# Inverse roots, squares and one expert's weighing moved between ScalarE, VectorE and GpSimd behind the attention of an eight-core decoder

## The chip, the cores and the metric

The kernel runs on all 8 cores of one Trainium2 chip. Each core runs the same program on other data, and they don't wait for each other. The metric is the device time of the slowest core in microseconds (us).

## What is computed

Two decoder layers on x of 8 sequences with 256 tokens of 128 features. Every core owns one sequence and returns its output. The reference, cut to its last lines:

```python
x = x + rnn(_layernorm(x))                       # gated recurrence, 256 wide
x = x + attention(_layernorm(x), ctx, distances) # 16 heads, bias -log(distance) * |scale|
x = x + moe(_layernorm(x))                       # 8 experts, top 2, limited capacity, plus its input
x = x + linear_attention(_layernorm(x))          # 16 heads, gated state
x = x + mlstm(_layernorm(x), ctx)                # 4 heads of 32, each head's output normed
x = x + moe(_layernorm(x))                       # 8 experts, top 2, no limit
def _layernorm(x, axis=-1, eps=1e-05):
    return (x - m) / jnp.sqrt(v + eps)           # m, v: mean and variance of x
```

The mLSTM's head output h is divided by a normalizer and then normed: `hn = (h - mean) * jax.lax.rsqrt(var + NORM_EPS) * outnorm_weight`. The first expert block has a capacity that counts over all sequences. So each core must know the expert choices of the sequences ahead of its own. That is why every core computes the recurrence and the attention for all eight.

## The kernel before, in words

The sequences are worked off in eight slots, the own one first. In a slot, the recurrence (`rnn`), the projections (`proj`), the attention (`attention`, 16 units of two heads and 128 queries) and what becomes of it (`outcome`) run side by side, those of later slots ahead of time. A table of numbers gives each step a place in each engine's order: a step is a generator that yields a number, and `course` merges them by it. The engines meet only through semaphores. Every engine works strictly in its order.

For a slot other than the own, `outcome` on DVE divides the heads' router logits (`head_logit`, L1639), sums them over the heads (L1655), adds the part that doesn't come from the heads (`logit_x`, L1658), and then chooses: `choose_steps` compares each expert's logit with each other's, into `cmp_eq` (L1613, masked in L1617) and `cmp_gt` (L1614), adds the two (L1620) and counts (L1623). An expert is chosen when its count is below 2 (`sel_other`, L1664). The same steps serve the own choice of both expert blocks.

Behind the last slot comes a chain in which each engine waits for the others:

- `combine`: PE gets the last ranks (L1217), DVE cuts the gates by the capacity (`gate`, L1736). ACT weighs experts 0 to 2 in place (L848), PE adds them up with an identity product (L1224), while DVE adds experts 3 to 7 onto `x_e0` (L1744). DVE adds both to `x_mid` (L1748).
- `middle`: norm 3 and the linear attention, norm 4 and the mLSTM.
- `tail`: the head norm of the mLSTM. DVE copies the heads' weights (L1838) and values (L1839) out of PSUM bank 7, squares (L1843), sums (L1847), and makes the variance (L1852). GpSimd takes its power of -0.5 (L702). DVE multiplies by the norm weight (L1854) and by the root (L1857) and adds `x_lin` (L1858).
- `second_moe`: norm 5, the router (L1336), and the eight experts, products up (L1347), Gelu on ACT, products down (L1161).

A norm is `layer_norm` on DVE: statistics (L1394, L1398), then plus epsilon (L1400). GpSimd takes the power (`inverse_root`, L596), DVE writes `xn` (L1406), PE turns it (L930), ACT copies it out of PSUM (`turn_out`, L717).

In the gaps PE multiplies zeros, so as not to stand idle. These products stand in PE's order like any other (`keep_clock`, L925), with counts that are written out:

```python
def keep_clock(products, idle=6):
    for _ in range(products):
        nc.tensor.matmul(bank[idle][:, 0:S], idle_zeros[:, 0:P], idle_zeros[:], start=True, stop=True)
```

There are 8 ahead of the last ranks, 7 ahead of norm 3's turn, 6 ahead of norm 4's; in `tail` 4, a wait for the variance, and 8 more. A product of f32 shows as two matmuls in the trace.

ACT has its functions in table sets. The kernel loads them by name: `TANH_EXP` in the loop, `LN_EXP` at the end of the linear attention (L872), `GELU` ahead of the second expert block (L899).

## Time and profile before

| | us |
|---|---|
| median of three runs | 342.32 |
| lowest and highest of them | 341.32, 349.32 |
| the profiled execution's own time | 340.43 |
| its span, slowest core (core 7) | 338.7 |
| its span, fastest core (core 2) | 332.5 |
| busy in core 7's span: PE, DVE, ACT, GpSimd | 303.1, 232.6, 243.6, 69.5 |

The profile records one execution. The span goes from a core's first to its last instruction, and the execution's own time has what lies around it as well. A busy time says how long an engine had work, not that the end waited for it: PE's 303.1 us hold the products of zeros too.

### The profile page before, as it was taken

What the parts mean: (1) busy time and instruction counts of PE and PEld (TensorE: products, weight loads), DVE (VectorE), ACT (ScalarE), POOL (GpSimd) and SP (SyncE); (2) the same over time, 40 slices, a digit from 0 to 9 for tenths busy, and PEclk for the clock granted to TensorE, in tenths of its full rate; (3) what the DMA queues carried; (4) which work ended last, traced back from release to release, by engine and by line L of the source; (5) the groups of instructions that cost most, each with busy time, mean ns of one, the idle gap of its engine ahead of it and who ended that gap; (6) DMA issues with size and microseconds to landing.
All of it is one profiled execution on the core that took longest, in us unless ns stands there. A gap on an engine that the chain in (4) does not pass through costs nothing.

```text
span 338.7 us, 8409 instructions; the slowest of 8 cores (332.5 to 338.7 us)
## 1 busy us (share of the span) xinstructions
PE 303.1 (90%) x2821; PEld 251.2 (74%) x2821; DVE 232.6 (69%) x973; ACT 243.6 (72%) x560; POOL 69.5 (21%) x95
## 2 busy tenths in 40 slices
PE   1887778999899999999999989999978998979996
PEld 1676557777778887878888867789857785857995
DVE  3567767689979979989969968667528584542112
ACT  1784696999899999989989989888862321314541
POOL 4133232052241250250250140000000230220000
PEclk9999997999999999999999999999999999987999
DMA  7745159439248128416015115931120000000000
GB/s 188 242 136 138 32 137 276 134 105 198 60 120 208 33 66 184 114 56 149 3 46 135 26 38 140 273 95 37 63 63 2 0 0 2 0 0 2 2 2 15
DMA packets 27003, 29.83 MB, mean 88 GB/s; under 512 B 2984, under 2 KB 21808, under 8 KB 25968
## 3 DMA queue, kind: packets, MB, share of 16 engines
q1 hardware_dynamic: 26960, 29.29, 32.6%
q8 instruction: 23, 0.38, 0.5%
q14 instruction: 20, 0.16, 0.2%
HBM read 24.95 MB, written 4.33 MB: 86 GB/s over the span
## 4 chain that ended last, share of the span: by engine, by line
PE 65%; DVE 10%; ACT 7%; issue 7%; DMA 6%; SPq 2%; POOL 2%; DVEq 0%; POOLq 0%; ACTq 0%
PE bank L1076 12%; PE bank L1161 8%; PE bank L1098 8%; PE bank L1057 6%; PE bank L1347 5%; PE bank L938 4%; PE bank L1180 4%; DMA kr<-bounce_k 3%; ACT prob L801 2%; PE bank L947 2%; ACT pT L788 2%; PE bank L930 2%; PE bank L1131 2%; DMA rnn_pack<-in_rnn_pack 2%; PE bank L925 1%
## 5 line engine op out<-in xcount | busy, mean ns | idle before, releaser
L801 ACT ACTIVATE prob<-mix,mneg 128x256 f32<-128x256 f32 x256 | 120.3, 511 | 10.1 <-DVE mneg L1598 10.0
L1598 DVE CUSTOM_DVE_ANT_0 mix<-bank,nb 128x256 f32<-128x256 f32 x256 | 97.1, 418 | 20.6 <-PE bank L1057 19.0
L1076 PE MATMUL bank<-rnn_pack,prob 128*128 128x128 f32 x512 | 79.0, 277 | 3.9 <-ACT pT L788 3.7
L1076 PEld LDWEIGHTS bank<-rnn_pack,prob 128*128 128x128 f32 x512 | 58.4, 141 | 14.7 <-issue 6.4
L788 ACT COPY pT<-bank 128x512 f32<-128x512 f32 x112 | 64.9, 580 | 6.2 <-PE bank L1076 6.2
L1057 PE MATMUL bank<-kr,qr 72*128 72x256 bf16 x256 | 49.4, 274 | 6.2 <-DVE mneg L1598 3.5
L1098 PE MATMUL bank<-pT,v_pad 128*32 128x128 f32 x1024 | 35.2, 279 | 3.4 <-ACT pT L788 3.1
L1098 PEld LDWEIGHTS bank<-pT,v_pad 128*32 128x32 f32 x1024 | 26.9, 111 | 12.0 <-ACT pT L788 7.0
L1057 PEld LDWEIGHTS bank<-kr,qr 72*128 72x128 bf16 x256 | 23.4, 99 | 15.5 <-DVE mneg L1598 6.9
L1161 PE MATMUL bank<-w_down,hid 128*128 128x128 f32 x256 | 31.1, 275 | 0.0
L1161 PEld LDWEIGHTS bank<-w_down,hid 128*128 128x128 f32 x256 | 30.2, 192 | 0.4
L925 PE MATMUL bank<-idle_zeros 128*128 128x256 f32 x120 | 28.8, 385 | 1.0 <-ACT y_exp L848 1.0
L938 PE MATMUL bank<-n_rnn_xnT,rnn_pack 128*128 128x256 f32 x96 | 28.6, 411 | 1.1 <-ACT n_rnn_xnT L717 1.1
L925 PEld LDWEIGHTS bank<-idle_zeros 128*128 128x128 f32 x120 | 21.9, 190 | 4.2 <-ACT y_exp L848 1.1
L907 ACT ACTIVATE hid<-bank,later_pack 128x256 f32<-128x256 f32 x32 | 13.4, 471 | 14.5 <-PE bank L1347 14.3
L725 ACT ACTIVATE mix<-bank,b_rnn_half 128x256 f32<-128x256 f32 x48 | 20.8, 476 | 3.3 <-PE bank L938 3.3
L1598 DVE DVE_READ_ACCUMULATOR2_ANT mneg<- 128x1 f32 x256 | 21.2, 83 | 0.0
L938 PEld LDWEIGHTS bank<-n_rnn_xnT,rnn_pack 128*128 128x128 f32 x96 | 17.3, 206 | 3.8 <-ACT n_rnn_xnT L717 1.7
L1877 DVE SCALAR_TENSOR_TENSOR x_e<-bank,gate,x_e 128x128 f32<-128x128 f32 x16 | 4.9, 346 | 20.2 <-PE bank L1161 20.2
L1347 PE MATMUL bank<-n_moe_xnT,w_up 128*128 128x256 f32 x64 | 18.0, 435 | 0.0
L642 POOL TENSOR_TENSOR mix<-mix,qk_p 128x512 f32<-128x512 f32 x7 | 8.1, 1160 | 45.0 <-DVE qk_p L1571 45.0
L1180 PE MATMUL bank<-n_moe_xnT,w_up 128*128 128x256 f32 x64 | 16.6, 381 | 0.6 <-DVE hid L1729 0.6
(269 smaller groups left out, 433.4 us busy)
## 6 DMA issues: line engine op xcount, KB each, us to landing
w_up<-in_w_up SPq DMA_DIRECT2D x8, 512.0 KB, 7.3
w_down<-in_w_down SPq DMA_DIRECT2D x8, 512.0 KB, 8.5
qr<-bounce_q SPq DMA_DIRECT2D x18, 192.0 KB
kr<-bounce_k SPq DMA_DIRECT2D x18, 192.0 KB
nb<-in_dist SPq DMA_DIRECT2D x8, 256.0 KB, 5.0
bounce_k<-qk_p SPq DMA_DIRECT2D x8, 192.0 KB, 2.5
bounce_q<-qk_p SPq DMA_DIRECT2D x7, 192.0 KB, 2.2
kr<-bounce_k SPq DMA_DIRECT2D x12, 96.0 KB
```

Source lines behind the costliest of these rows:

```text
L725: ins = nc.scalar.activation(dst[:, e], gate_bank(k, g)[:, e * S:(e + 1) * S], ACT.Tanh, bias=b_rnn_half[:, g * EH + e:g * EH + e + 1], sc ...
L788: nc.scalar.copy(pT[:, unit % PT_RING], bank[TURN + unit % 2][:]).then_inc(pT_act.sem, 1)
L801: last = nc.scalar.activation(prob[:, unit % PROB_RING, j], sc[:, unit % SC_RING, j], ACT.Exp, scale=-1.0, bias=mneg[:, k % 2, col:col + 1])
L925: nc.tensor.matmul(bank[idle][:, 0:S], idle_zeros[:, 0:P], idle_zeros[:], start=True, stop=True)
L938: ins = nc.tensor.matmul(gate_bank(k, g)[:, half(e)], w_rnn[:, c * P:(c + 1) * P], n_rnn.xnT[:], start=True, stop=True)
L1057: last = nc.tensor.matmul(bank[SCORE + unit % 2][:, half(j)], qr[:, k % 2, h, tok(qt)], kr[:, k % 2, h, :], start=True, stop=True)
L1076: last = nc.tensor.transpose(bank[TURN + unit % 2][:, tok(NT * j + kt)], prob[:, unit % PROB_RING, j, tok(kt)], ident[:])
L1098: last = nc.tensor.matmul(bank[VALUE][g * GROUP:(g + 1) * GROUP, to:to + P], window, pT[:, unit % PT_RING, tok(NT * j + kt)], start=first, ...
L1161: last = nc.tensor.matmul(to[:, tok(n)], hid[:, e % HID_RING, c, tok(n)], w_down[:, e, c], start=(c == 0), stop=(c == FC - 1))
L1180: last = nc.tensor.matmul(moe_bank(e, bank[RNN])[:, half(c)], w_up[:, e, f:f + P], n_moe.xnT[:], start=True, stop=True)
L1347: last = nc.tensor.matmul(bank[2 * (e % 2) + c2][:, half(c)], w_up[:, e, f:f + P], n_moe.xnT[:], start=True, stop=True)
L1598: last = nc.vector.tensor_tensor_reduce(sc[:, unit % SC_RING, j], bank[SCORE + unit % 2][:, j * S:(j + 1) * S], nb[:, k, qt], 1.0, BIG, AL ...
```

## The change

What it does, by place:

- Norms 3, 4 and 5: the variance goes to ACT, which writes Ln(variance + epsilon) and then Exp of -0.5 times that. GpSimd's power and DVE's epsilon step are gone. The first three norms stay as they were. `combine` now loads `LN_EXP`, and `middle` loads `TANH_EXP` again behind norm 3's root.
- `tail`: ACT squares the head values out of PSUM bank 7, once DVE has copied the weights out of it. DVE no longer copies the values; it multiplies them out of PSUM by the norm weight. The root is Ln and Exp on ACT. The normalizer's lower bound is kept below 1e12.
- Each choice: the equal and the larger table lie side by side in one tile `cmp` and are counted together. The logits' own part is written as a 17th head into `head_logit`, which has a ring of three, and is summed with the heads.
- `combine`: GpSimd weighs expert 3, PE sums it with ACT's three, in the order 0, 1, 3, 2, and DVE adds experts 4 to 7.
- Room: `bo_rep` lies in a buffer of norm 5, `idle_zeros` has half its columns and is read twice, the late norms share their semaphores.

```diff
 
 
...
-        logit_x = sb("logit_x", [P, SLOTS, NT, NE])
...
-        cmp_gt = sb("cmp_gt", [P, NT, NE, NE])
-        cmp_eq = sb("cmp_eq", [P, NT, NE, NE])
+        cmp = sb("cmp", [P, NT, NE, 2, NE])
...
-        var_ready = [sig(f"var_ready{j}", 1) for j in range(6)]
...
+        var_ready = [sig(f"var_ready{j}", 1) for j in range(3)] + 3 * [sig("var_ready_late", 1)]
...
             def combine():
-                pass
+                pool.wait_ge(gates_cut.sem, 1)
+                pool.wait_ge(y_ready.sem, POOL_EXPERT + 1)
+                for n in range(NT):
+                    last = nc.gpsimd.tensor_scalar(y_exp[:, POOL_EXPERT, n], y_exp[:, POOL_EXPERT, n], gate[:, n, POOL_EXPERT:POOL_EXPERT + 1],
+                                                   None, ALU.mult)
+                last.then_inc(pool_weighed.sem, 1)
...
             def middle():
                 yield 0.0
-                inverse_root(3, 0)
...
-                yield 0.44
-                inverse_root(4, 0)
...
             def tail():
-                yield 0.0
-                pool.wait_ge(hvar_ready.sem, 1)
-                nc.gpsimd.tensor_tensor(mstat[:, 3], mstat[:, 2], mhalf[:], ALU.pow).then_inc(hrstd_ready.sem, 1)
+                yield from ()
...
             def second_moe():
-                inverse_root(5, 0)
+                pass
...
             act.preload_act_table_set(TANH_EXP)
+
+            def inverse_root(j):
+
+                b, n = norms[j], j - FIRST_LATE
+                act.wait_ge(var_ready[j].sem, n + 1)
+                nc.scalar.activation(b.ve[:], b.mv[:, :, 1], ACT.Ln, bias=norm_eps[:, 0:1]).then_inc(log_ready.sem, 1)
+                act.wait_ge(log_ready.sem, LOGS_AT[n])
+                nc.scalar.activation(b.rstd[:], b.ve[:], ACT.Exp, scale=-0.5).then_inc(rstd_ready[j].sem, 1)
...
             def combine():
+                act.preload_act_table_set(LN_EXP)
                 act.wait_ge(gates_cut.sem, 1)
...
             def middle():
                 k = 0
+                yield 0.0
+                inverse_root(3)
+                act.preload_act_table_set(TANH_EXP)
                 yield 0.03
-                turn_out(3, bank[7], k)
+                turn_out(3, bank[7], 0)
...
                 act.preload_act_table_set(LN_EXP)
+                yield 0.44
+                inverse_root(4)
                 yield 0.46
-                turn_out(4, bank[7], k)
+                turn_out(4, bank[7], 1)
...
 
             def tail():
-                yield from ()
+                yield 0.0
+                act.wait_ge(weights_read.sem, 1)
+                nc.scalar.activation(hsq, bank[7][:, 0:NT * MH * (MD + 1)].rearrange("p (g d) -> p g d", d=MD + 1)[:, :, 0:MD], ACT.Square
+                                     ).then_inc(h_squared.sem, 1)
+                yield 0.5
+                act.wait_ge(hvar_ready.sem, 1)
+                nc.scalar.activation(mstat[:, 3], mstat[:, 2], ACT.Ln).then_inc(log_ready.sem, 1)
+                act.wait_ge(log_ready.sem, 3)
+                nc.scalar.activation(mstat[:, 3], mstat[:, 3], ACT.Exp, scale=-0.5).then_inc(hrstd_ready.sem, 1)
 
             def second_moe():
-                turn_out(5, bank[7], 0)
+                inverse_root(5)
+                turn_out(5, bank[7], 2)
                 act.wait_ge(route_in[1].sem, 1)
                 nc.scalar.activation(ex[:], ex[:], ACT.Exp).then_inc(route_exp[1].sem, 1)
                 act.preload_act_table_set(GELU)
...
-                    nc.tensor.matmul(bank[idle][:, 0:S], idle_zeros[:, 0:P], idle_zeros[:], start=True, stop=True)
+                    nc.tensor.matmul(bank[idle][:, 0:S], idle_zeros[:], idle_zeros[:].unsqueeze(1).to_broadcast([P, NT, P]), start=True, stop=True)
 
             def turn(j, dst, k):
...
                 last.then_inc(rank_psum.sem, 1)
                 pe.wait_ge(expert_weighed.sem, 1)
                 keep_clock(1)
-                for e in range(ACT_EXPERTS):
-                    pe.wait_ge(expert_weighed.sem, e + 1)
+                for e in (0, 1, POOL_EXPERT, 2):
+                    if e == POOL_EXPERT:
+                        pe.wait_ge(pool_weighed.sem, 1)
+                    else:
+                        pe.wait_ge(expert_weighed.sem, e + 1)
                     last = nc.tensor.matmul(bank[PROJ][:, 0:S], ident[:], y_exp[:, e].rearrange("p n d -> p (n d)"),
                                             start=e == 0, stop=e == ACT_EXPERTS - 1)
...
                     last = nc.vector.bn_aggr(b.mv[:, n], b.stats[:, n])
+                if j >= FIRST_LATE:
+                    last.then_inc(var_ready[j].sem, 1)
+                    return
                 link(last)
                 nc.vector.tensor_scalar(b.ve[:], b.mv[:, :, 1], 1e-5, None, ALU.add).then_inc(var_ready[j].sem, 1)
...
-                    last = nc.vector.scalar_tensor_tensor(logit_x[:, k, n], bank[PROJ][:, n * NE:(n + 1) * NE], n_att.std[:, n:n + 1],
+                    last = nc.vector.scalar_tensor_tensor(head_logit[:, k % HEAD_LOGITS, n, H], bank[PROJ][:, n * NE:(n + 1) * NE], n_att.std[:, n:n + 1],
...
-                done = mark(nc.vector.tensor_tensor(cmp_eq[:], other, mine, ALU.is_equal))
-                nc.vector.tensor_tensor(cmp_gt[:], other, mine, ALU.is_gt)
+                same, larger = cmp[:, :, :, 0], cmp[:, :, :, 1]
+                done = mark(nc.vector.tensor_tensor(same, other, mine, ALU.is_equal))
+                nc.vector.tensor_tensor(larger, other, mine, ALU.is_gt)
                 yield place(0.48)
                 after(done)
-                done = mark(nc.vector.tensor_tensor(cmp_eq[:], cmp_eq[:], lower[:].unsqueeze(1).to_broadcast([P, NT, NE, NE]), ALU.mult))
+                done = mark(nc.vector.tensor_tensor(same, same, lower[:].unsqueeze(1).to_broadcast([P, NT, NE, NE]), ALU.mult))
                 yield place(0.71)
                 after(done)
-                done = mark(nc.vector.tensor_tensor(cmp_gt[:], cmp_gt[:], cmp_eq[:], ALU.add))
-                yield place(0.04)
-                after(done)
-                done = mark(nc.vector.tensor_reduce(cnt[:], cmp_gt[:], AX_X, ALU.add))
+                done = mark(nc.vector.tensor_reduce(cnt[:], cmp[:].rearrange("p n e t o -> p n e (t o)"), AX_X, ALU.add))
                 yield place(0.33)
                 after(done)
...
-                scaled = attn if k == 0 else head_logit
-                ins = nc.vector.tensor_tensor(scaled[:], by_head[:, :, :, 0:HD], rsum[:].unsqueeze(3).to_broadcast([P, NT, H, HD]), ALU.mult)
...
-                done = mark(nc.vector.tensor_reduce(logit[:], head_logit[:].rearrange("p n h e -> p n e h"), AX_X, ALU.add))
+                dve.wait_ge(lx_ready.sem, k)
+                done = mark(nc.vector.tensor_reduce(logit[:], head_logit[:, k % HEAD_LOGITS].rearrange("p n h e -> p n e h"), AX_X, ALU.add))
                 yield out_at(k, 0.75)
-                after(done)
-                done = mark(nc.vector.tensor_tensor(logit[:], logit[:], logit_x[:, k], ALU.add))
-                yield out_at(k, 0.47)
                 after(done)
                 yield from choose_steps(lambda step: out_at(k, 0.14 + step))
...
-                for e in range(ACT_EXPERTS, NE):
+                for e in range(POOL_EXPERT + 1, NE):
                     for n in range(NT):
-                        if e > ACT_EXPERTS:
+                        if e > POOL_EXPERT + 1:
                             after(added[n])
...
-                nc.vector.tensor_scalar(efm[:], efm[:], 1e-6, None, ALU.add).then_inc(efm_room.sem, 1)
+                nc.vector.tensor_scalar(efm[:], efm[:], 1e-6, 1e12, ALU.add, ALU.min).then_inc(efm_room.sem, 1)
...
-                weight = mark(nc.vector.tensor_copy(nrm_g, hb[:, :, MD]))
-                copied = mark(nc.vector.tensor_copy(hc, hb[:, :, 0:MD]))
-                after(weight)
-                size = mark(nc.vector.scalar_tensor_tensor(nrm[:], nrm[:], -1.0, nrm[:], ALU.mult, ALU.max))
-                after(copied)
-                squares = mark(nc.vector.tensor_tensor(hsq, hc, hc, ALU.mult))
-                after(size)
-                bounded = mark(nc.vector.scalar_tensor_tensor(nrm[:], nrm[:], 1e-6, efm[:], ALU.add, ALU.max))
-                after(squares)
+                values = bank[7][:, 0:NG * (MD + 1)].rearrange("p (n h d) -> p n h d", n=NT, h=MH)[:, :, :, 0:MD]
+                by_weight = onw[:].rearrange("p (h d) -> p h d", h=MH).unsqueeze(1).to_broadcast([P, NT, MH, MD])
+                nc.vector.tensor_copy(nrm_g, hb[:, :, MD]).then_inc(weights_read.sem, 1)
+                dve.wait_ge(weights_read.sem, 1)
+                link(nc.vector.scalar_tensor_tensor(nrm[:], nrm[:], -1.0, nrm[:], ALU.mult, ALU.max))
+                link(nc.vector.scalar_tensor_tensor(nrm[:], nrm[:], 1e-6, efm[:], ALU.add, ALU.max))
+                floor = mark(nc.vector.scalar_tensor_tensor(rn_g, nrm_g, 1e-6, nrm_g, ALU.mult, ALU.mult))
+                dve.wait_ge(h_squared.sem, 1)
                 summed = mark(nc.vector.tensor_reduce(mstat[:, 1], hsq, AX_X, ALU.add))
-                after(bounded)
-                floor = mark(nc.vector.scalar_tensor_tensor(rn_g, nrm_g, 1e-6, nrm_g, ALU.mult, ALU.mult))
+                after(floor)
                 after(summed)
-                after(floor)
                 nc.vector.scalar_tensor_tensor(mstat[:, 2], mstat[:, 1], 1.0 / MD, rn_g, ALU.mult, ALU.add).then_inc(hvar_ready.sem, 1)
-                hc_t = hc.rearrange("p (n h) d -> p n (h d)", n=NT)
-                link(nc.vector.tensor_tensor(hc_t, hc_t, onw[:].unsqueeze(1).to_broadcast([P, NT, D]), ALU.mult))
+                link(nc.vector.tensor_tensor(hc.rearrange("p (n h) d -> p n h d", n=NT), values, by_weight, ALU.mult))
                 yield 0.5
                 dve.wait_ge(hrstd_ready.sem, hrstd_ready.at(k, 1))
                 link(nc.vector.tensor_tensor(hn, hc, per_head(mstat[:, 3]), ALU.mult))
                 link(nc.vector.tensor_tensor(x_e1[:], hn.rearrange("p (n h) d -> p n (h d)", n=NT), x_lin[:], ALU.add))
```

On ACT, the place is from the copy of the last slot's values (`value`) to the linear attention. `ve` and `rstd` are the logarithm and the root of a norm. Before:

```order
L817 COPY value<-bank 128x512
L848 ACTIVATE y_exp<-y_exp,gate 128x128 x6
L717 COPY n_rnn_xnT<-bank 128x256
L858 ACTIVATE mix<-mix 128x256 x2
L860 COPY mix<-bank 128x256
```

and now:

```order
L832 COPY value<-bank 128x512
L860 ACT_TABLE_LOAD
L864 ACTIVATE y_exp<-y_exp,gate 128x128 x6
L726 ACTIVATE n_rnn_ve<-n_rnn_mv,norm_eps 128x2
L728 ACTIVATE n_rnn_rstd<-n_rnn_ve 128x2
L871 ACT_TABLE_LOAD
L732 COPY n_rnn_xnT<-bank 128x256
L877 ACTIVATE mix<-mix 128x256 x2
```

A table load has come ahead of the weighing, and Ln, Exp and a second table load between the weighing and the copy of norm 3's turned tile.

On PE, the place is the combine up to norm 3's turn. `y_exp` are the weighed experts. Before:

```order
L925 MATMUL bank<-idle_zeros 128x256 x8
L1217 MATMUL bank<-sel_other,counting 128x16 x2
L925 MATMUL bank<-idle_zeros 128x256
L1224 MATMUL bank<-y_exp,rnn_pack 128x256 x3
L925 MATMUL bank<-idle_zeros 128x256 x7
L930 MATMUL bank<-rnn_pack,n_rnn_xn 128x128 x2
```

and now:

```order
L955 MATMUL bank<-idle_zeros 128x256 x8
L1247 MATMUL bank<-sel_other,counting 128x16 x2
L955 MATMUL bank<-idle_zeros 128x256
L1257 MATMUL bank<-y_exp,rnn_pack 128x256 x4
L955 MATMUL bank<-idle_zeros 128x256 x7
L960 MATMUL bank<-rnn_pack,n_rnn_xn 128x128 x2
```

One product of 128x256 more stands between the ranks and the products of zeros.

On DVE, the place is from the last head of the mLSTM to norm 5. `mix` holds the values, squares and results, `mstat` the sums and the variance. Before:

```order
L1838 COPY nrm<-bank 128x8
L1839 COPY mix<-bank 128x256
L1841 SCALAR_TENSOR_TENSOR nrm<-nrm 128x8
L1843 TENSOR_TENSOR mix<-mix 128x256
L1845 SCALAR_TENSOR_TENSOR nrm<-nrm,efm 128x8
L1847 TENSOR_REDUCE mstat<-mix 128x8
L1849 SCALAR_TENSOR_TENSOR rn<-nrm 128x8
L1852 SCALAR_TENSOR_TENSOR mstat<-mstat,rn 128x8
L1854 TENSOR_TENSOR mix<-mix,later_pack 128x256
L1857 TENSOR_TENSOR mix<-mix,mstat 128x256
L1858 TENSOR_TENSOR x_e<-mix,x_lin 128x256
L1394 BN_STATS n_moe_stats<-x_e 128x6 x2
```

and now:

```order
L1871 COPY nrm<-bank 128x8
L1873 SCALAR_TENSOR_TENSOR nrm<-nrm 128x8
L1874 SCALAR_TENSOR_TENSOR nrm<-nrm,efm 128x8
L1875 SCALAR_TENSOR_TENSOR rn<-nrm 128x8
L1877 TENSOR_REDUCE mstat<-mix 128x8
L1880 SCALAR_TENSOR_TENSOR mstat<-mstat,rn 128x8
L1881 TENSOR_TENSOR mix<-bank,later_pack 128x256
L1884 TENSOR_TENSOR mix<-mix,mstat 128x256
L1885 TENSOR_TENSOR x_e<-mix,x_lin 128x256
L1427 BN_STATS n_moe_stats<-x_e 128x6 x2
```

The copy of the values and the squaring are gone, the three small steps stand together ahead of the sum, and the product with the norm weight reads the bank.

## Rows read from the trace of the kernel before

**Rows 1.** The cores view: span and mean granted TensorE clock.
```profile
core 1: 338.6 us, clock 0.980
...
core 7: 338.7 us, clock 0.985
```

**Rows 2.** Chain of waits, core 7: start us, us, what, at the second expert block.
```profile
301.89 1.02 PE bank L1336 x4
302.91 6.48 PE bank L1347 x16
```

**Rows 3.** Chain of waits, core 1, the same place.
```profile
305.06 0.61 PE bank L1336 x4
305.67 3.56 PE bank L1347 x16
```

**Rows 4.** Windows of 1 us, core 7: busy by engine, granted clock (PEclk), DMA.
```profile
302.00:303.00 1.00, 1.00 (x5) 1.00 (x6) 0.05 (x1) 0.00 (x0) 0.00 (x0) 0.50 0.00 0
```

**Rows 5.** Timeline, core 7, last choice and combine: start us, us, engine line.
```profile
254.22 3.70 PE L925 MATMUL bank<-idle_zeros 128*128 128x256 f32 x16
...
257.52 0.23 DVE L1664 TENSOR_SCALAR sel_other<-cnt,att_pack 128x16 bf16<-128x16 f32 x1
...
257.81 0.21 PE L1217 MATMUL bank<-sel_other,counting 128*128 128x16 bf16 x2
...
258.26 1.86 ACT L848 ACTIVATE y_exp<-y_exp,gate 128x128 f32<-128x128 f32 x6 [5.00 <-DVE gate L1736]
258.26 2.71 DVE L1744 SCALAR_TENSOR_TENSOR x_e<-y_exp,gate,x_e 128x128 f32<-128x128 f32 x10
...
259.55 1.46 PE L1224 MATMUL bank<-y_exp,rnn_pack 128*128 128x256 f32 x6
...
261.11 0.42 DVE L1748 TENSOR_TENSOR x_mid<-bank,x_e 128x256 f32<-128x256 f32 x1
```

**Rows 6.** Timeline, core 7, the norm behind the combine.
```profile
260.84 3.19 PE L925 MATMUL bank<-idle_zeros 128*128 128x256 f32 x14
...
262.20 0.25 DVE L1398 BATCH_NORM_AGGREGATE n_rnn_mv<-n_rnn_stats 128x2 f32<-128x6 f32 x2
...
263.49 0.62 DVE L1406 TENSOR_SCALAR n_rnn_xn<-x_mid,n_rnn_mv,n_rnn_rstd 128x128 f32<-128x128 f32 x2 [0.83 <-POOL n_rnn_rstd L596]
...
264.64 0.37 ACT L717 COPY n_rnn_xnT<-bank 128x256 f32<-128x256 f32 x1 [4.51 <-PE bank L930]
```

**Rows 7.** Timeline, core 7, the linear attention's end and the second norm.
```profile
272.41 1.28 ACT L872 ACT_TABLE_LOAD   x1
...
280.84 0.61 DVE L1406 TENSOR_SCALAR n_rnn_xn<-x_lin,n_rnn_mv,n_rnn_rstd 128x128 f32<-128x128 f32 x2 [0.82 <-POOL n_rnn_rstd L596]
...
288.65 0.21 ACT L884 ACTIVATE efm<-uT 128x8 f32<-128x8 f32 x1 [3.73 <-DVE uT L1812]
```

**Rows 8.** Timeline, core 7, from the last head to the last norm.
```profile
293.63 5.74 PE L925 MATMUL bank<-idle_zeros 128*128 128x256 f32 x24
293.83 0.17 DVE L1838 COPY nrm<-bank 128x8 f32<-128x8 f32 x1 [1.11 <-PE bank L1319]
...
294.82 0.42 DVE L1847 TENSOR_REDUCE mstat<-mix 128x8 f32<-128x256 f32 x1
...
295.42 0.17 DVE L1852 SCALAR_TENSOR_TENSOR mstat<-mstat,rn 128x8 f32<-128x8 f32 x1
...
297.52 0.43 DVE L1857 TENSOR_TENSOR mix<-mix,mstat 128x256 f32<-128x256 f32 x1 [1.60 <-POOL mstat L702]
...
300.34 0.60 DVE L1406 TENSOR_SCALAR n_moe_xn<-x_e,n_moe_mv,n_moe_rstd 128x128 f32<-128x128 f32 x2 [0.81 <-POOL n_moe_rstd L596]
...
300.99 0.44 PE L930 MATMUL bank<-rnn_pack,n_moe_xn 128*128 128x128 f32 x2 [1.63 <-DVE n_moe_xn L1406]
```

**Rows 9.** Groups of GpSimd, core 7: count | busy us, mean ns | idle before.
```profile
L648 POOL TENSOR_SCALAR nb<-nb,dscale_abs 128x512 f32<-128x512 f32 x7 | 11.0, 1572 | 0.0
```

**Rows 10.** Waits of PE, core 1, 58 to 252 us: total, times, longest.
```profile
PE bank L1057 <- DVE mneg L1598: 1.7, 4, 0.7
```

57 lines of the change are left out of this document (34 added, 23 removed).

## The prediction

> **What bounds the kernel now.** I read the cores view first. Core 7 ends last in the profiled execution, core 1 only 0.1 us before it [rows 1]. The reader is to see that they are late for different reasons. The chain of waits of both ends in the same stage, the second expert block, and its first step is the sixteen up products of experts 0 and 1: 6.48 us on core 7, 3.56 us on core 1 [rows 2, 3]. The windows say why: on core 7 the granted clock there is 0.50 (1.2 GHz, the lower level) [rows 4]. On core 1 the same products come 2.8 us later (305.67 against 302.91) at more than half the price, so it lost its time before that.
>
> Then I read the timeline from the last choice on, because only one engine at a time is on the path there. Between weighing and norms the chain goes DVE, GpSimd, DVE, PE, ACT, and PE fills its gaps with products of zeros (keep_clock). These products are in program order, so PE can't take up real work before they are through. That decides what a saving on DVE is worth, and I compare each with it.
>
> **The change, part by part.** Times are of core 7.
>
> *Last choice.* DVE drops the addition of the logits' own part (an operation this small takes about 0.17, as the copy of 128x8 does [rows 8], with its link 0.21) and the addition of the two comparison tables (128x128 values; one such product of the combine takes 0.27, ten of them 2.71 [rows 5], with its link 0.32). The count now sums 256 values: 0.42 as in the sum of 128x256 [rows 8], 0.13 to 0.15 more than one 128x128 step. The sum over heads grows by a seventeenth, 0.04. Net 0.36 per choice. Behind the last slot PE has 16 zero passes from 254.22 on; a pass is issued every 0.217 (six passes of weighing take 1.46, a single one 0.38 of it [rows 5]), so they let PE go at 257.69. Its next product, the rank, starts at 257.81, when the choice ends at 257.75 [rows 5]. So of 0.36 only 0.12 can count: the cover is PE's own filler.
>
> *Combine.* DVE adds four experts instead of five: 10 products in 2.71 become 8, the last ending 0.53 earlier, at 260.4. But PE sums four weighed experts instead of three, 8 passes instead of 6, from 259.55 on: +0.43. Before, DVE ended at 260.97 and PE at 261.01, and x_mid started at 261.11 [rows 5]; both were just in time, and PE is now alone late. ACT has weighed its third expert by 260.12, well ahead of its passes (now 260.84). GpSimd weighs expert 3 with a factor per partition. The nearest row is 1.57 for 128x512 with such a factor [rows 9]: between 0.39 (in proportion) and 1.57 (no shorter) for one of the two products. I take 0.5, nearer to the proportional end, since most of such a row is columns: done by 259.2, PE needs it at 260.3. At the upper end it is done at 261.3 and costs 1.0. Net for x_mid: -0.12 + 0.43, start 261.42.
>
> *Norm behind the combine.* From the end of the statistics (262.45) to xn (263.49) it takes 1.04 now: epsilon on DVE, power on GpSimd, two handovers [rows 6]. Instead ACT does Ln and Exp on 128x2: each 0.21 as in the 128x8 exponential [rows 7], with three hops of 0.02 to 0.03 some 0.50, which saves 0.53. The statistics now end at 262.77, so xn starts at 263.27 and PE could turn it at 263.93. But PE sits behind 14 zero passes; they start after the sum's 8 passes (259.43 + 8 x 0.217 = 261.17) and end at 264.20. And ACT must load the tanh table between Exp and its copy of the turned tile: 1.28 [rows 7], from 263.26 to 264.54. PE turns in 0.44, so the copy starts at 264.68; before it was 264.64 [rows 6]. Combine and first norm together: +0.04, nothing. The new load of the log table ahead of the weighing lies in five idle microseconds of ACT [rows 5], and costs nothing.
>
> *Second norm.* Same chain; the log table is there already. DVE waited 0.82 [rows 7]; with the epsilon step and the handover 1.01 become 0.50. -0.51, and the zero passes there end at about 280.9, before the earliest turn (281.0).
>
> *Behind the heads.* Now DVE goes copy, copy, square, sum: the last head's weight is copied at 293.83 and the variance is out at 295.59 [rows 8]. After: the weight's copy to 294.00, then ACT squares 128x256 out of PSUM. The nearest rows are 0.37 (a copy of as much out of PSUM [rows 6]) and 0.62 (two of ACT's six 128x128 products with a factor, 1.86 in all [rows 5]); I take 0.47, nearer to the row that reads PSUM. It ends at 294.50, while DVE does three small linked steps until 294.6. The sum starts at 294.56, the variance is out at 295.20: 0.39 saved. From there to the scaling it took 1.93 (GpSimd's power of 128x8); with Ln and Exp 0.50, 1.43 saved. The weight product (0.42, now out of PSUM) ends at 295.6, before 295.7. The last norm saves 0.50 (DVE waited 0.81 [rows 8]). Together 2.32, xn starts at 298.02, and PE could turn at 298.68. PE's 24 zero passes no longer have a wait in their middle: 293.60 + 24 x 0.217 = 298.81. The turn moves from 300.99 to 298.81, **-2.18**. The bounds, if the square or a logarithm costs 0.25 more each: -1.6.
>
> *Attention loop.* Six inner choices free 0.36 each on DVE, 2.2 us. PE waited for DVE's scores only 1.7 us in 194 [rows 10]. So the gain lies between 1.7 and, since the order of small steps shifts, -0.3; I take 0.1. The renamed buffers, shared semaphores and the halved zero tile add no step that waits.
>
> **Sum** on this execution: +0.04 - 0.51 - 2.18 - 0.1 = -2.75. Core 1, which kept its clock, goes from 338.6 to 335.85. Core 7's turn comes right behind its zero passes, where there was a gap of 1.63 [rows 8]. The clock had fallen just behind that gap, so I expect the fall to go with it: 6.48 - 3.56 = 2.9 more for core 7, and 0.4 for the router products ahead (1.02 against 0.61 [rows 2, 3]). Core 1 is then last, and with the 1.73 outside the span (340.43 - 338.7) this execution would be at 337.6. The median of the three runs, 342.32, is 1.9 above the profiled one. An execution in which a core as late as core 1 also had the fall would be up to 3.3 longer (those 2.9 and 0.4), so part of the 1.9 is probably this fall, which then goes too. I carry 1.1 of it: **338.7 us**.
>
> **Rivals.**
> *A, the fall moves to a late core.* All stages behind the combine shift by 0.5 to 2.8 us, and cores of one execution differ in whether the fall hits them [rows 1, 4]. For it: PE still has short gaps around each turn. Against: the longest of them is gone. If core 1 now has it, 338.6 - 2.75 + 3.3 + 1.73 = 340.9: **slower** than the 340.4 of before. It decides from 2.75 us of lost clock on.
> *B, the table switch costs more than its row.* If ACT needs as much again as the load itself shows before it does its next copy, it is ready at 263.26 + 2.56 = 265.82 instead of 264.68: +1.14, 339.8. Against it: the load's row stands alone, with no other stall beside it on ACT. The Trainium skill (ScalarE: Activation LUTs, What ACT_TABLE_LOAD costs) counts a drain of some 1380 ns beside the load's 1283; by that page the copy would start at about 265.9, 1.2 late.
> *C, GpSimd starves.* DVE's eight products, with two SBUF operands, run without a break until 260.3. If GpSimd can't get at SBUF beside them, its two products end at 261.4, PE's last four passes follow, x_mid starts at 262.5: +1.1, 339.8. For it: nothing in the trace has these two kinds side by side. Against it: seven GpSimd products have a mean of 1.57 [rows 9] in a loop where DVE is nearly always busy, though it reads PSUM there. The Trainium skill (SBUF — State Buffer, SBUF: two separate sides) calls the port pair of VectorE and GpSimd an exclusive lock when VectorE has two SBUF inputs; by that rule C is what happens at worst, or single waits of one DVE product each, which the slack of 1.1 hides.
> *D, DVE's freed time counts in the loop.* All 1.7 of the wait goes: 337.1.
> *E, the fall was in most executions of before on a late core.* Then it all goes from the median: 342.32 - 2.75 - 3.3 = 336.3.
>
> **How the numbers follow.** My forecast 0.48, A 0.12, B 0.08, C 0.07, D 0.10, E 0.15. From the terms' good ends (-2.18, -0.53, -0.12, -1.7) to the bad ones (-1.6, -0.3, +1.2, +0.3) the sum runs from -4.5 to -0.4, 335.9 to 340.0 for the profiled execution; the median may lie up to 1.9 above. Range 335.8 to 341.6. Faster by over 2% (below 335.5; 2% is about what a measurement of this kernel tells from no change) needs E with D: 0.11. Slower by over 2% needs several falls: 0.02. Within: 0.87.
>
> **What would show it.** In the new profile: x_mid starts about 3.7 behind the rank product (now 3.30), right after PE's last summing pass, with DVE idle before it; the gap between the statistics and xn is 0.5 in all three norms; a table load of 1.28 ends 0.1 before the first norm's copy; GpSimd's two products take about 0.5 each; from the last head's product to the turn it is 5.0 us instead of 7.2, with zero passes right up to it; the sixteen up products take 3.56 on every core. The prediction is wrong if x_mid is later than that, if a gap follows the table load, or if the up products are at clock 0.50 on the last core.

## The result, and the profile after

Over twelve runs each, the kernel before has a median of 341.85 us and the changed one 338.72 us (335.77 to 349.8). The ratio is 0.9894, with a 95% interval of 0.9865 to 0.9924: about 1.1% faster. It compares only the fast runs of both kernels, since in some executions one core or a whole die runs for long at the lower clock, whatever the kernel. The profiled execution took 340.69 us, with a span of 338.6 on core 5.

The combine first, in the timeline of the changed kernel's core 5 (start us, us, engine line, idle before and its releaser):

```profile
260.02 3.70 PE L955 MATMUL bank<-idle_zeros 128*128 128x256 f32 x16
...
262.94 0.23 DVE L1696 TENSOR_SCALAR sel_other<-cnt,att_pack 128x16 bf16<-128x16 f32 x1
...
263.55 0.20 PE L1247 MATMUL bank<-sel_other,counting 128*128 128x16 bf16 x2
...
264.00 1.87 ACT L864 ACTIVATE y_exp<-y_exp,gate 128x128 f32<-128x128 f32 x6 [3.65 <-DVE gate L1768]
264.00 2.42 DVE L1776 SCALAR_TENSOR_TENSOR x_e<-y_exp,gate,x_e 128x128 f32<-128x128 f32 x8
264.07 1.39 POOL L682 TENSOR_SCALAR y_exp<-y_exp,gate 128x128 f32<-128x128 f32 x2 [10.49 <-DVE gate L1768]
...
265.28 1.89 PE L1257 MATMUL bank<-y_exp,rnn_pack 128*128 128x256 f32 x8
...
267.28 0.43 DVE L1780 TENSOR_TENSOR x_mid<-bank,x_e 128x256 f32<-128x256 f32 x1 [0.87 <-PE bank L1257]
```

Against [rows 5]: the choice ends at 263.17, but the rank product (L1247) starts at 263.55, when the 16 passes of zeros, begun at 260.02, are through. That is 3.53 behind the first pass, where it was 3.59. PE then sums in 8 passes instead of 6, and x_mid starts 3.73 behind the rank product instead of 3.30. DVE waited 0.87 for it: its part of the work was done long before.

The norm behind it, same view:

```profile
268.37 0.25 DVE L1431 BATCH_NORM_AGGREGATE n_rnn_mv<-n_rnn_stats 128x2 f32<-128x6 f32 x2
268.65 0.30 ACT L726 ACTIVATE n_rnn_ve<-n_rnn_mv,norm_eps 128x2 f32<-128x2 f32 x1 [2.78 <-DVE n_rnn_mv L1431]
268.98 0.20 ACT L728 ACTIVATE n_rnn_rstd<-n_rnn_ve 128x2 f32<-128x2 f32 x1
269.21 1.28 ACT L871 ACT_TABLE_LOAD   x1
269.22 0.60 DVE L1442 TENSOR_SCALAR n_rnn_xn<-x_mid,n_rnn_mv,n_rnn_rstd 128x128 f32<-128x128 f32 x2 [0.60 <-ACT n_rnn_rstd L728]
...
270.03 0.38 PE L960 MATMUL bank<-rnn_pack,n_rnn_xn 128*128 128x128 f32 x2
270.50 0.37 ACT L732 COPY n_rnn_xnT<-bank 128x256 f32<-128x256 f32 x1
```

Against [rows 6]: statistics to xn take 0.60 (268.62 to 269.22) instead of 1.04. PE's turn ends at 270.41, and the copy starts at 270.50, right where the table load ends (270.49). Nothing else stands between the load and the copy. A second cost beside the load, as rival B had it, would be a gap here, and there is none. The Trainium skill (ScalarE: Activation LUTs, What ACT_TABLE_LOAD costs) has the load at about 1283 ns, as here, and a drain of some 1380 ns with each switch; this trace shows no such drain: ACT's Exp ends 0.03 ahead of the load and the copy starts 0.01 behind it.

From the last head on, same view:

```profile
299.09 5.43 PE L955 MATMUL bank<-idle_zeros 128*128 128x256 f32 x24
299.30 0.17 DVE L1871 COPY nrm<-bank 128x8 f32<-128x8 f32 x1 [1.10 <-PE bank L1352]
299.50 0.39 ACT L916 ACTIVATE mix<-bank 128x256 f32<-128x256 f32 x1 [2.54 <-DVE nrm L1871]
...
299.90 0.17 DVE L1875 SCALAR_TENSOR_TENSOR rn<-nrm 128x8 f32<-128x8 f32 x1
299.99 0.41 DVE L1877 TENSOR_REDUCE mstat<-mix 128x8 f32<-128x256 f32 x1
300.50 0.17 DVE L1880 SCALAR_TENSOR_TENSOR mstat<-mstat,rn 128x8 f32<-128x8 f32 x1
...
300.70 0.21 ACT L920 ACTIVATE mstat<-mstat 128x8 f32<-128x8 f32 x1 [0.82 <-DVE mstat L1880]
300.94 0.21 ACT L922 ACTIVATE mstat<-mstat 128x8 f32<-128x8 f32 x1
301.25 0.42 DVE L1884 TENSOR_TENSOR mix<-mix,mstat 128x256 f32<-128x256 f32 x1 [0.25 <-ACT mstat L922]
...
303.08 0.30 ACT L726 ACTIVATE n_moe_ve<-n_moe_mv,norm_eps 128x2 f32<-128x2 f32 x1 [1.93 <-DVE n_moe_mv L1431]
...
303.65 0.60 DVE L1442 TENSOR_SCALAR n_moe_xn<-x_e,n_moe_mv,n_moe_rstd 128x128 f32<-128x128 f32 x2 [0.60 <-ACT n_moe_rstd L728]
...
304.36 0.39 PE L960 MATMUL bank<-rnn_pack,n_moe_xn 128*128 128x128 f32 x2
304.79 0.37 ACT L732 COPY n_moe_xnT<-bank 128x256 f32<-128x256 f32 x1 [1.17 <-PE bank L960]
...
305.68 3.70 PE L1380 MATMUL bank<-n_moe_xnT,w_up 128*128 128x256 f32 x16
```

Against [rows 8]: from the first small copy (L1871) to the turn it takes 5.06 instead of 7.16. PE multiplies zeros right up to the turn, and the sixteen up products (L1380) run at full clock.

They did so on all eight cores. To compare kernels core by core, I took the distances between fixed starting points of each core's timeline. Within one kernel the cores agree to 0.02 us in each stage of a few us (to 0.04 over the 45 us of the last row), unless the clock falls:

| from ... to ..., us | before | changed |
|---|---|---|
| rank product to x_mid | 3.30 | 3.73 |
| rank product to norm 3's copy | 6.83 | 6.94 |
| norm 3's copy to norm 4's copy | 17.34 | 16.92 |
| norm 4's copy to the head norm's first step | 11.85 | 11.85 |
| head norm's first step to norm 5's copy | 7.64 | 5.49, on cores 1 and 7 7.16 |
| first to last of the sixteen up products | 3.54, on cores 3, 5, 7 5.2 to 6.5 | 3.54 on all |
| rank product to PE's turn of the last gates, clock held | 48.08 | 45.62 |

So the stages gave 2.46 us, and 0.06 more ahead of the rank product. The line with 7.16 is new. The chain of waits of the changed kernel's core 7, and a window of it:

```profile
295.90 6.95 PE bank L955 x24
302.85 0.23 PE bank L960 x2
```

```profile
296.00:297.00 1.00, 1.00 (x4) 0.75 (x4) 0.90 (x5) 0.38 (x1) 0.00 (x0) 0.50 0.00 0
```

On this core the clock fell to 0.50 just as PE began its 24 passes of zeros. They took 6.95 instead of 5.3, and PE could not take up the turn before they were through. Cores 0 and 2 of the kernel before had the same fall at the same place. The timeline of core 2:

```profile
290.91 7.11 PE L925 MATMUL bank<-idle_zeros 128*128 128x256 f32 x24
...
292.95 1.75 POOL L702 TENSOR_TENSOR mstat<-mstat,mhalf 128x8 f32<-128x8 f32 x1 [3.61 <-DVE mstat L1852]
...
298.28 0.44 PE L930 MATMUL bank<-rnn_pack,n_moe_xn 128*128 128x128 f32 x2 [0.25 <-DVE n_moe_xn L1406]
```

Its passes took 7.11, yet the turn had to wait for xn anyway (its idle time ends with DVE's L1406), so the fall cost nothing. GpSimd's slow power had covered it. The change took that cover away, and such a core gets 0.8 us from the stages (48.08 to 47.30) instead of 2.5.

### The profile page after: what moved, and what is told of

It is laid out like the page before. It is cut to its first block, busy times and chain, and to the rows that moved or that the text cites. A ratio compares the mean times of both kernels' runs of the same rounds, so it can differ in the third digit from the quotient of the medians.

```text
span 338.6 us, 8401 instructions; the slowest of 8 cores (332.2 to 338.6 us)
## 1 busy us (share of the span) xinstructions
PE 303.4 (90%) x2823; PEld 252.1 (74%) x2823; DVE 229.4 (68%) x950; ACT 249.1 (74%) x571; POOL 66.7 (20%) x94
## 4 chain that ended last, share of the span: by engine, by line
PE 67%; DVE 11%; ACT 9%; issue 8%; DMA 3%; SPq 1%; POOL 0%; DVEq 0%; ACTq 0%; POOLq 0%
PE bank L1106 13%; PE bank L1128 9%; PE bank L1191 9%; PE bank L1087 6%; PE bank L968 5%; PE bank L1380 4%; PE bank L1210 4%; PE bank L955 3%; ACT prob L816 3%; ACT pT L803 2%; DVE mix L1634 2%; PE bank L1161 2%; PE bank L977 2%; PE bank L960 2%; DMA rnn_pack<-in_rnn_pack 1%
## 5 line engine op out<-in xcount | busy, mean ns | idle before, releaser
L1106 PE MATMUL bank<-rnn_pack,prob 128*128 128x128 f32 x512 | 80.4, 280 | 3.9 <-ACT pT L803 3.8
L1106 PEld LDWEIGHTS bank<-rnn_pack,prob 128*128 128x128 f32 x512 | 59.8, 144 | 15.3 <-issue 6.8
L1087 PE MATMUL bank<-kr,qr 72*128 72x256 bf16 x256 | 50.1, 279 | 8.6 <-DVE mneg L1634 3.4
L968 PE MATMUL bank<-n_rnn_xnT,rnn_pack 128*128 128x256 f32 x96 | 30.0, 426 | 1.1 <-ACT n_rnn_xnT L732 1.1
L968 PEld LDWEIGHTS bank<-n_rnn_xnT,rnn_pack 128*128 128x128 f32 x96 | 18.0, 214 | 4.0 <-ACT n_rnn_xnT L732 1.7
L1210 PE MATMUL bank<-n_moe_xnT,w_up 128*128 128x256 f32 x64 | 16.6, 381 | 0.2 <-DVE hid L1761 0.2
L1617 DVE COPY pT<-bank 128x512 f32<-128x512 f32 x16 | 11.0, 689 | 8.2 <-PE bank L1106 8.2
```

The source lines that it names most:

```text
L968: ins = nc.tensor.matmul(gate_bank(k, g)[:, half(e)], w_rnn[:, c * P:(c + 1) * P], n_rnn.xnT[:], start=True, stop=True)
L1087: last = nc.tensor.matmul(bank[SCORE + unit % 2][:, half(j)], qr[:, k % 2, h, tok(qt)], kr[:, k % 2, h, :], start=True, stop=True)
L1106: last = nc.tensor.transpose(bank[TURN + unit % 2][:, tok(NT * j + kt)], prob[:, unit % PROB_RING, j, tok(kt)], ident[:])
L1210: last = nc.tensor.matmul(moe_bank(e, bank[RNN])[:, half(c)], w_up[:, e, f:f + P], n_moe.xnT[:], start=True, stop=True)
```

## The experiments

Each kernel was timed beside the kernel before on the same chip, in five rounds where a ratio is given. The intervals of these short series reach 0.3 to 0.9% to either side; the distances between starting points decide most questions.

**Without GpSimd's expert.** GpSimd's combine() is left empty, and PE and DVE take the experts as before.

```diff
             def combine():
-                pool.wait_ge(gates_cut.sem, 1)
...
-                last.then_inc(pool_weighed.sem, 1)
+                pass
...
-                for e in (0, 1, POOL_EXPERT, 2):
...
+                for e in range(ACT_EXPERTS):
...
-                for e in range(POOL_EXPERT + 1, NE):
+                for e in range(ACT_EXPERTS, NE):
...
```

> The changed kernel, but expert 3 is weighed and added by DVE as before; GpSimd has no part in the combine, PE sums three experts. Theory (PE's own passes set the start of x_mid, GpSimd's help buys nothing): PE has 6 passes instead of 8, so x_mid starts 3.30 us behind the rank product instead of 3.73, and norm 3's copy on ACT starts 6.5 instead of 6.95 behind it; the kernel gains 0.4 us on the changed one, ratio to before about 0.988. Rival (DVE is the one that is late without GpSimd's help): x_mid stays at 3.7 or later and the time is that of the changed kernel, 0.989, or worse.

Measured: x_mid 3.30 behind the rank product, norm 3's copy 6.51, on all eight cores; ratio 0.9933 (0.9893 to 0.9973). The timeline of core 4:

```profile
264.01 2.73 DVE L1768 SCALAR_TENSOR_TENSOR x_e<-y_exp,gate,x_e 128x128 f32<-128x128 f32 x10
...
265.29 1.46 PE L1249 MATMUL bank<-y_exp,rnn_pack 128*128 128x256 f32 x6
...
266.86 0.42 DVE L1772 TENSOR_TENSOR x_mid<-bank,x_e 128x256 f32<-128x256 f32 x1
```

DVE's ten products end at 266.74 and PE's six passes at 266.75: both just in time, as before. GpSimd's help took nothing from the end and added two passes on PE, 0.43 us. The ratio can't tell 0.4 us from nothing, and is on the worse side of the 0.988 foretold; the distances settle it.

**Norm 3's root on GpSimd again.** GpSimd's `middle` gets its call back (the first lines of the diff), ACT's loses it, both table loads go with it, and DVE adds the epsilon again. The counts of the semaphore `log_ready` change with it.

```diff
             def middle():
                 yield 0.0
+                inverse_root(3, 0)
...
-                act.preload_act_table_set(LN_EXP)
...
-                inverse_root(3)
-                act.preload_act_table_set(TANH_EXP)
...
-                if j >= FIRST_LATE:
+                if j > FIRST_LATE:
```

> The changed kernel, but norm 3 takes its root on GpSimd as before (epsilon on DVE, power on GpSimd), and ACT loads neither the log table ahead of the weighing nor the tanh table behind it. Theory (Ln and Exp on ACT are worth 0.4 here, and the table load of 1.28 only just doesn't show): norm 3's copy starts about 7.35 us behind the rank product instead of 6.95, 0.4 us slower than the changed kernel. Rival (the table load sets the start of the copy, so that the logarithm is no gain here): the copy starts at 6.9 or earlier, same time or better.

Measured: norm 3's copy 7.25 behind the rank product (changed kernel 6.94); ratio 0.9954 (0.9915 to 0.9992). The logarithm is worth 0.31 here, less than its 0.44 on the way to xn: in the changed kernel the copy waits for the load of the tanh table (above), and the last run below, with the load behind the copy and one product of zeros less, gets 0.15 of it back.

**The kernel before, with 11 products of zeros instead of 8 behind the variance.**

```diff
                 pe.wait_ge(hvar_ready.sem, 1)
-                keep_clock(8)
+                keep_clock(11)
```

> The kernel before, with 11 products of zeros instead of 8 behind the head norm's variance, so that PE has no gap of 1.6 us ahead of norm 5's turn. Nothing else changes. Theory (the gap brings on the half clock at the up products): the sixteen up products of experts 0 and 1 take 3.56 us on all eight cores, where they took 5.2 to 6.5 on three of eight; the time is 0.3 to 1.5 us below before, ratio 0.996 to 0.999. Rival (the clock falls for another reason, or the fall is not on the last core in most executions): some cores still take over 5 us, or none does and the time is that of before within 0.1%.

Measured: up products 3.54 on all eight cores, but norm 5's copy 8.46 instead of 7.63 behind the first step on six of them; ratio 0.9992 (0.9952 to 1.0031). From the chain of waits of core 2:

```profile
298.67 8.24 PE bank L925 x30
306.91 0.23 PE bank L930 x2
...
308.20 3.56 PE bank L1347 x16
```

With the gap filled, no core has the fall at the up products. That is thin by itself: six of the eight had their fall among the zeros just before, and in the kernel before neither core with that fall had a second one. Only cores 0 and 1 put the theory to the test. The fall among the zeros was on six cores now instead of two, but this isn't the edit's doing, since each of these falls begins ahead of the first product that was added; what the edit does is to make it cost 0.83. Of the time, the rival's second half came out: that of before. And three cores of the kernel before (1, 4 and 6) kept their clock behind the same gap; the timeline of core 1:

```profile
304.16 0.44 PE L930 MATMUL bank<-rnn_pack,n_moe_xn 128*128 128x128 f32 x2 [1.63 <-DVE n_moe_xn L1406]
```

Its up products took 3.56 [rows 3]. So the gap can bring the fall, and doesn't always.

**The changed kernel without these 8.**

```diff
                 pe.wait_ge(hvar_ready.sem, 1)
-                keep_clock(8)
```

> The changed kernel without the 8 products of zeros behind the head norm's variance: PE is through with the first four after 1.7 us and then stands idle for about 3.3 us until norm 5's turn. Theory (an unbroken PE is what keeps the clock at the up products; the passes also delay the turn by some 0.1): the turn comes 0.1 earlier, but on three or more of eight cores the up products of experts 0 and 1 take over 5 us instead of 3.56, and the time is 1 to 3 us above the changed kernel's, ratio 0.992 to 0.999. Rival (the shorter chain alone makes the gain): up products 3.56 on all cores and ratio 0.989.

Measured: up products 5.2 to 5.7 on cores 0 to 3, and nowhere 3.54; ratio 0.9991 (0.9959 to 1.0022). PE was idle for 3.3 us ahead of the turn, 1.9 and 2.2 on the two cores whose clock fell among the four products that were left. The copy behind the turn came 0.1 to 0.3 later instead of earlier: on most cores PE had the lower clock by then. A second from the windows of core 4, behind the idle stretch:

```profile
297.00:298.00 1.00, 0.00 (x0) 0.00 (x0) 0.93 (x4) 0.00 (x0) 0.00 (x0) 1.00 0.00 0
...
302.00:303.00 1.00, 1.00 (x3) 0.82 (x4) 0.93 (x6) 0.43 (x2) 0.00 (x0) 0.50 0.00 0
```

The shorter chain alone, without the zeros beside it, gives nothing that can be measured.

**6 products of zeros instead of 8 ahead of the last ranks.**

```diff
             def combine():
-                keep_clock(8)
+                keep_clock(6)
```

> The changed kernel with 6 instead of 8 products of zeros ahead of the last slot's ranks. Theory (in the changed kernel PE's own passes, not the choice, set the start of the rank product): the passes end 2.6 us after they begin, the choice at 3.15, and the rank product starts 3.2 behind the first pass instead of 3.53; all that follows keeps its distances, so 0.33 us are gained up to the second expert block. Rival (the choice was already the last to arrive): 3.53 as before.

Measured, in the timeline of core 0:

```profile
258.54 2.84 PE L955 MATMUL bank<-idle_zeros 128*128 128x256 f32 x12
...
261.46 0.23 DVE L1696 TENSOR_SCALAR sel_other<-cnt,att_pack 128x16 bf16<-128x16 f32 x1
261.75 0.11 PEld L1247 LDWEIGHTS bank<-sel_other,counting 128*128 128x128 bf16 x2 [0.78 <-DVE sel_other L1696]
```

The rank product starts 3.21 behind the first pass, and now PE waits for the choice (L1696). All later distances are unchanged. The choice's shorter chain had been hidden by PE's own passes.

**The head norm's root on GpSimd again.**

```diff
-        mhalf = sb("mhalf", [P, NT])
+        mhalf = sb("mhalf", [P, NT * MH])
...
+                pool.wait_ge(hvar_ready.sem, 1)
+                nc.gpsimd.tensor_tensor(mstat[:, 3], mstat[:, 2], mhalf[:], ALU.pow).then_inc(hrstd_ready.sem, 1)
...
-                nc.scalar.activation(mstat[:, 3], mstat[:, 2], ACT.Ln).then_inc(log_ready.sem, 1)
-                act.wait_ge(log_ready.sem, 3)
-                nc.scalar.activation(mstat[:, 3], mstat[:, 3], ACT.Exp, scale=-0.5).then_inc(hrstd_ready.sem, 1)
```

> The changed kernel, but the head norm's root is taken by GpSimd's power of 128x8 as before. Theory (this root is the largest single part of the gain): the power takes 1.74 where Ln and Exp take 0.46, and norm 5's copy starts some 6.8 us behind the first step of the head norm instead of 5.49; PE then has a gap of about 1.2 us ahead of norm 5's turn, and the sixteen up products take over 5 us on one or more of the eight cores. Rival (the square and the order of the small steps carry the gain, or PE's passes hide the root): 5.5 to 5.9, up products 3.54 on all cores.

Measured: norm 5's copy 6.75 behind the first step on six cores, and on all of these the up products take 5.1 to 5.2. On the two others the clock had fallen among the zeros: 7.16, and up products 3.54. So this root gives 1.26 of the 2.15, and the rest of the tail 0.89. The idle time of PE ahead of the turn was 1.05 on the six cores: a gap shorter than that of the kernel before (1.63) can bring the fall too.

**DVE begins when GpSimd is through.**

```diff
                 added = [None] * NT
+                dve.wait_ge(pool_weighed.sem, 1)
```

> The changed kernel, but DVE starts to add experts 4 to 7 only when GpSimd has weighed expert 3, so that the two don't run side by side. Theory (GpSimd's 0.70 for a product of 128x128 with a factor per partition, where 0.5 was taken, is the wait for DVE's two-operand products): alone the two take about 1.0 us instead of 1.39, and DVE's eight take 2.2 instead of 2.42. Rival (0.70 is what such a product costs): 1.39 and 2.2 to 2.4, x_mid 0.3 to 0.5 us later than in the changed kernel.

Measured, timeline of core 2:

```profile
263.16 1.18 POOL L682 TENSOR_SCALAR y_exp<-y_exp,gate 128x128 f32<-128x128 f32 x2 [10.48 <-DVE gate L1768]
...
264.48 2.32 DVE L1777 SCALAR_TENSOR_TENSOR x_e<-y_exp,gate,x_e 128x128 f32<-128x128 f32 x8 [1.43 <-POOL y_exp L682]
```

Side by side it was 1.39 and 2.42. So most of GpSimd's price is its own, 0.59 for a product; being side by side costs 0.21 on one engine and 0.10 on the other. x_mid comes 0.47 later. The Trainium skill (SBUF — State Buffer, SBUF: two separate sides) calls the shared port pair an exclusive lock that blocks the loser; what this case shows is short waits, not a GpSimd that stands still until DVE is through, so it agrees only in that there is a price.

**Four edits joined.** They are, in the diff's order: no expert on GpSimd (only one of its lines is shown), ACT's tanh table loaded behind the copy, one product of zeros less ahead of the last ranks, and one less ahead of norm 3's turn.

```diff
...
                 inverse_root(3)
-                act.preload_act_table_set(TANH_EXP)
                 yield 0.03
                 turn_out(3, bank[7], 0)
+                act.preload_act_table_set(TANH_EXP)
...
-                keep_clock(8)
+                keep_clock(7)
...
+                for e in range(ACT_EXPERTS):
...
-                keep_clock(7)
+                keep_clock(6)
...
```

> The changed kernel with four edits: expert 3 on DVE again (as in the run without GpSimd's expert), the load of the tanh table behind norm 3's copy instead of ahead of it, 6 instead of 7 products of zeros ahead of norm 3's turn, 7 instead of 8 ahead of the last ranks. Theory: the rank product starts 3.2 behind the first pass of zeros (3.53), x_mid 3.30 behind the rank product (3.73), norm 3's copy 6.4 (6.95 in the changed kernel, 6.51 without GpSimd's expert), the stages behind it the same; 0.9 us less than the changed kernel in all, ratio to before 0.985 to 0.990. Rival (the table load then delays the first Exp of the linear attention, or the shorter filler lets the clock fall): copy to copy 0.3 us or more longer than 16.92, or up products over 5 us on some cores, and no gain on the changed kernel.

Measured: rank product 3.21 behind the first pass, x_mid 3.30, norm 3's copy 6.37, to norm 4's copy 16.98, and 45.12 in all instead of 45.62; ratio 0.9817 (0.9729 to 0.9904, from few executions). The load now stands in ACT's idle time, timeline of core 4:

```profile
267.96 0.37 ACT L727 COPY n_rnn_xnT<-bank 128x256 f32<-128x256 f32 x1 [1.17 <-PE bank L955]
268.35 1.28 ACT L868 ACT_TABLE_LOAD   x1
...
269.64 0.42 ACT L872 ACTIVATE mix<-mix 128x256 f32<-128x256 f32 x1
```

It costs 0.06 there. None of the eight cores had a fall behind the combine.

Three kernels were then run beside each other: the changed one again, the joined one again, and the joined one with `keep_clock(7)` instead of 8 behind the head norm's variance.

> The changed kernel once more, to stand beside the two others of this call on one chip. From the first products of zeros behind the last slot to the transposed gates: the rank product 3.53 behind the first pass, and 45.6 from there, or 47.3 on cores whose clock falls while PE multiplies zeros behind the heads. Ratio to before 0.989 if the stages' 2.5 us and a smaller share of falls at the up products make it, 0.993 if only the stages' 2.5 us do.

> The joined kernel once more (expert 3 on DVE, tanh table behind norm 3's copy, one product of zeros fewer ahead of norm 3's turn and one ahead of the last ranks). Stages 45.1 from the rank product (changed kernel 45.6) and 3.2 ahead of it (3.53). Theory: 0.8 us faster than the changed kernel beside it, so a ratio to before lower by 0.002 to 0.003; rival (the last run's eight cores without one fall were no accident of the moment): lower by 0.005 or more.

> The joined kernel with 7 instead of 8 products of zeros behind the head norm's variance. Theory: PE is through 0.43 earlier and waits some 0.35 for norm 5's turn; where the clock holds, the copy starts 5.4 behind the head norm's first step (5.49); where it falls among the products of zeros, 6.7 instead of 7.16; a gap this short brings no fall at the up products (3.54 on all cores), since gaps of 0.46 stand around each turn already. Rival (any gap there costs the clock): up products over 5 us on some cores.

| | median, us | ratio, interval | cores with a fall among the zeros |
|---|---|---|---|
| changed | 342.22 | 0.9951 (0.9910 to 0.9991) | 3 of 8 |
| joined | 340.13 | 0.9898 (0.9840 to 0.9955) | 0 of 8 |
| joined, less fill | 339.42 | 0.9859 (0.9801 to 0.9917) | 0 of 8 |

The changed kernel's ratio is 0.9951 here and was 0.9894 before: the same stages, 45.62 again, and another share of falls. The joined kernel's stages are 0.82 us shorter on every core, 0.32 ahead of the rank product and 0.50 behind it. Its ratio lies 0.005 below, but the intervals overlap. With less fill norm 5's copy came at 5.49, not at the 5.4 foretold: at full clock xn and not the zeros set the turn. PE's idle time ahead of the turn was 0.22, and the up products stayed at 3.54 on all cores, so this short gap brought no fall.

**Two of the four edits alone.** The changed kernel, with the load behind the copy and 6 products of zeros ahead of norm 3's turn:

> The changed kernel with only two of the joined kernel's edits: the tanh table is loaded behind norm 3's copy, and 6 instead of 7 products of zeros stand ahead of norm 3's turn. GpSimd still weighs expert 3. Theory: the copy, no longer behind the load, starts 6.8 us behind the rank product instead of 6.94, the next copy 16.98 behind it (16.92), so less than 0.1 us in all. If these two edits are what kept the joined kernel free of falls among the products of zeros behind the heads, norm 5's copy comes 5.49 behind the head norm's first step on all eight cores; if not, 7.16 on two to four of them.

Measured: the copy 6.79, to the next 16.98, so 0.08 in all; ratio 0.9949 (0.9906 to 0.9992). Three of eight cores had the fall among the zeros. So these two edits are not what kept the joined kernel free of it.

## Why the prediction was right, and where it was off

*What bounds the kernel.* Right: the stages behind the last slot were a chain, and the cores were late for different reasons. The attention loop is the same in both kernels: seven slots take 183.7 us on core 0 of either (sum of the distances between the copies of `value`). Its term, 0.1 of gain, was nothing: what is freed on DVE doesn't shorten the loop. Rival D fell.

*Last choice.* 0.12 was foretold, 0.06 came, and the reason was the one given: PE's own passes. The run with 6 products shows the hidden 0.32.

*Combine.* +0.43 was foretold and came. GpSimd's product took 0.70, where 0.5 was taken, and stayed within its slack. Rival C fell.

*First norm.* With +0.04 foretold for combine and norm, +0.05 came (0.11 more behind the rank product, 0.06 less ahead of it). Inside it Ln takes 0.30, not 0.21, and Exp 0.20; the Ln of the heads, which has no bias column, takes 0.21. Rival B fell.

*Second norm.* 0.51 foretold, 0.42 came, for the same mis-sized Ln.

*Behind the heads.* 2.18 foretold, 2.15 came where the clock held. The square took 0.39, below the 0.47 taken. The failing step is another: the zeros were counted at full clock only. On cores where the clock falls among them they take 1.67 longer and set the turn, and the term is 0.5. The longer case was left out, since in the kernel before these falls had no price.

*The fall at the up products.* That it needs PE's gap was right: in all runs together 57 cores came to the turn without the fall among the zeros and with 0.33 us of idle time or less on PE, and none had the fall behind it. Opening a gap in the changed kernel brought it on six cores of six with 1.05, and without the zeros the up products ran at the lower clock on all eight. But the prediction didn't see that the gap is not enough: core 1 of the kernel before, which it set beside core 7, had the same 1.63 and kept its clock, as cores 4 and 6 did. Rival A fell.

*The carry to the median.* 338.7 was foretold and 338.72 measured, but that is partly luck. From 342.32 it took the stages' 2.75 and some 0.9 for falls. The stages gave 2.5. The ratio of the first series stands for 3.6 (2.6 to 4.6), that of the second, with the same stages, for 1.7 (0.3 to 3.1). So 2.5 alone fits the second series and nearly the first, and what the falls add or take is not shown; how often the slowest core has which fall was not measured by itself. Rival E, 336.3, did not come. Most of a core's lateness comes from falls in the first slots: the copy of the first `value` starts between 66 and 80 us, while the seven distances from there to the last add up to 183.6 to 185.4 on every core of every run. This part no kernel here touched.

*The falls among the zeros.* The joined kernel had none on 24 cores in three runs, where the others had it on two to six of eight. Taking GpSimd's expert away alone left two, fewer zeros ahead of the ranks alone left four, the two other edits three. No single edit explains this, but the moment at which the heads begin does. In the granted clock of each core, the changes stand whole steps of one even spacing apart, those of the first slots and those behind the heads alike (on core 7 of the changed kernel at 33.1, 43.4, 296.0 and 299.4 us). In all 14 profiled executions, the 37 cores that had the fall had such a moment between 0.60 us ahead of the head norm's first step and 0.54 behind it; on the 75 others the next one lay 0.64 to 2.67 behind. For the changed kernel's 16 cores its median is 0.91, for the 24 of the joined one, which comes to the heads 0.8 us sooner, 1.70, and none is below 0.80. The run in which DVE waits for GpSimd comes there 0.47 later: 0.16, and six falls of eight. The same moments part the three cores of the kernel before that kept their clock behind the gap (the next moment 0.31 to 0.55 behind the turn) from the three that didn't (0.65 to 2.15). No run moved the heads and nothing else, and why a core's moments lie where they do is not shown.

## What to carry to other kernels

Before an engine's step is shortened, look at what else must be through by then. Filler that keeps an engine busy is work in its order: it hides a shorter chain, and when the clock falls it becomes the chain. A filler that prevents one fall is to be priced at the lower clock too. If work is handed to an idle engine, count what the join costs on the engine that adds the parts up. If a handful of cores shows more or fewer falls after an edit, look whether the falls begin ahead of it in the order of work before you credit it. Where executions differ core by core, distances between fixed points in each core's timeline show 0.1 us that a median over runs can't.

## What the runs showed of the hardware

- An activation of 128x2 takes 0.20 us (Exp), and 0.30 with a bias read from SBUF (Ln); Ln of 128x8 without such a bias takes 0.21. The Trainium skill (ScalarE: Activation LUTs, What ACT_TABLE_LOAD costs) has about 93 ns for such an operand, and the trace agrees.
- A table load of 1.28 us is followed at once by the next operation of ACT (0.01 us).
- GpSimd multiplies 128x128 by a column in 0.59 alone and in 0.70 beside DVE, while 128x512 takes 1.57 [rows 9]. A straight line through 0.59 and 1.57 leaves some 0.26 that doesn't grow with the columns (an estimate from these two, though DVE may have run beside the second).
- Behind PE's idle time ahead of the last turn, the granted clock of cores that had kept it until then fell to 0.50 on six of six with 1.05 us, on three of six with 1.63, on six of six with 3.3, and on none of 57 with 0.33 or less.
- The clock also fell to 0.50 while PE multiplied without a break (window 296 to 297 of core 7 above). Whether it did went with where the moments of the core's clock changes lay against the head norm's first step, on 112 cores of 112.
